# Value product of an attention step in one piece or in two halves of 256 columns

## The diff under test

The value product of a step is cut by columns: each of the four 512-column matmuls becomes two of 256 columns. The first four halves stay where the product was, the other four come at the end of the step, before the "O" event if there is one. Only the second part signals ScalarE.

```diff
@@ of_step
         if g >= PV_LAG:
-            yield ("PV", g - PV_LAG)
+            yield ("PV", g - PV_LAG, 0)
         yield ("ST", g, 2)
         yield from cut[1][0:1]
         yield ("ST", g, 3)
         yield from cut[1][1:2]
+        if g >= PV_LAG:
+            yield ("PV", g - PV_LAG, 1)
         if g % TPB == PV_LAG + 1 and g > TPB:
             yield ("O", g // TPB - 1)
@@ closing
-            yield ("PV", g)
+            for part in range(2):
+                yield ("PV", g, part)
@@ pv
-                _, g = event
+                _, g, part = event
                 ...
-                if kt == 0 and half:
-
-                    pe.wait_ge(s_pve, half)
-                pe.wait_ge(s_aread, a_turn["ST", g, 3] + 1)
+                if part == 0:
+                    if kt == 0 and half:
+
+                        pe.wait_ge(s_pve, half)
+                    pe.wait_ge(s_aread, a_turn["ST", g, 3] + 1)
+                cols = slice(part * QC // 2, (part + 1) * QC // 2)
                 for i in range(4):
-                    last = nc.tensor.matmul(banks[7][32 * i:32 * i + VW, :], v_all[:, p, kt, i // 2, :], probs[:, g % 4, i, :],
-                                            start=(kt == 0), stop=(kt == TPB - 1), tile_position=(0, 32 * i))
-                last.then_inc(s_pv, 1)
+                    last = nc.tensor.matmul(banks[7][32 * i:32 * i + VW, cols], v_all[:, p, kt, i // 2, :], probs[:, g % 4, i, cols],
+                                            start=(kt == 0 and part == 0), stop=(kt == TPB - 1 and part == 1), tile_position=(0, 32 * i))
+                if part:
+                    last.then_inc(s_pv, 1)
```

## The computation

```python
q, k, v = proj(wq, bq), proj(wk, bk), proj(wv, bv)      # 2 x 16 heads x 2048 x 16
q = q * cos + rotate_half(q) * sin                      # k likewise
scores = jnp.einsum('bhqd,bhkd->bhqk', q, k) / np.sqrt(HD)
attn = jax.nn.softmax(scores, axis=-1)
out = jnp.einsum('bhqk,bhkd->bhqd', attn, v)
...
x = _layernorm(x + out @ wo.T + bo)
x = _layernorm(x + ffn(x))     # top 3 of 12 experts, 256 -> 1024 -> 256, exact gelu
```

## The kernel as it stood

| quantity | value |
|---|---|
| median of three runs | 2647.91 us |
| profiled execution, its own time | 2658.26 us |
| its span | 2656.5 us |
| PE, DVE, ACT busy, whole span | 2373.0, 2129.9, 1787.0 us |
| maximum of 1024 columns on DVE, L951 | 1220 ns each, x1024; idle before it 237.5 us |
| exponential on ACT, L786 | 602 ns each, x2048; idle before it 344.5 us |
| PV matmul instruction, L621 | 605 ns each, x4096 |
| 1000 to 1300 us: PE, DVE, ACT busy | 282.78, 252.98, 231.16 us, granted clock 1.00 |
| 400 to 1400 us: S matmuls, four a step | x1368, so 342 steps of 2.92 us |

### Profiler output for the unedited kernel

One profiled execution on the slowest core, in us unless ns is written; L12 is line 12 of the kernel. 1 busy time (PEld: TensorE's weight loads), 2 busy tenths in 40 slices (PEclk: granted clock), 3 DMA queues, 4 the chain that ended last, 5 costly groups with the idle time before them and its releaser, 6 DMA issues.

```text
span 2656.5 us, 45646 instructions
## 1 busy us (share of the span) xinstructions
PE 2373.0 (89%) x15744; PEld 1429.2 (54%) x15744; DVE 2129.9 (80%) x3479; ACT 1787.0 (67%) x3527; POOL 524.1 (20%) x437
## 2 busy tenths in 40 slices
PE   7799999999999999999999998574599999999993
PEld 3443333333333333333333333263599999999993
DVE  7987888888888888888888885075589888898985
ACT  0017777777777777777777777331588888888881
POOL 1201011101101110110110100357222222322222
PEclk9959999999999999999999999675799999999996
DMA  1000000000000010000000000124555546545334
GB/s 66 20 0 1 1 1 1 1 1 1 1 1 1 1 33 1 1 1 1 1 1 1 1 1 1 36 96 154 162 153 134 137 115 166 136 120 150 87 57 141
DMA packets 85284, 131.68 MB, mean 50 GB/s; under 512 B 15648, under 2 KB 74400, under 8 KB 79008
## 3 DMA queue, kind: packets, MB, share of 16 engines
q1 hardware_dynamic: 63264, 101.21, 12.1%
q0 software_dynamic: 21888, 28.72, 5.7%
HBM read 164.52 MB, written 40.87 MB: 77 GB/s over the span
## 4 chain that ended last, share of the span: by engine, by line
PE 73%; ACT 9%; DVE 9%; POOL 4%; issue 4%; DMA 1%; SPq 0%; POOLq 0%; DVEq 0%; ACTq 0%
PE bank L621 19%; PE bank L609 19%; PE bank L723 13%; ACT probs L786 9%; PE wide L742 7%; PE bank L742 6%; POOL slots L496 3%; DVE mpart L951 3%; PE wide L584 3%; PE bank L570 2%; PE bank L595 2%; PE wide L708 1%; DVE qk L897 1%; DVE arena L894 1%; DVE arena L891 1%
## 5 line engine op out<-in xcount | busy, mean ns | idle before, releaser
L951 DVE TENSOR_REDUCE mpart<-wide 128x1 f32<-128x1024 f32 x1024 | 1213.8, 1220 | 237.5 <-PE wide L584 227.8
L786 ACT ACTIVATE probs<-bank 128x512 f32<-128x512 f32 x2048 | 1068.2, 602 | 344.5 <-PE bank L609 344.4
L584 PE MATMUL wide<-kq 48*128 48x512 f32 x2048 | 810.0, 470 | 15.4 <-DVE mpart L951 14.4
L609 PE MATMUL bank<-kq 50*128 50x512 f32 x2048 | 758.2, 450 | 60.9 <-ACT probs L786 46.2
L609 PEld LDWEIGHTS bank<-kq 50*128 50x128 f32 x2048 | 338.6, 186 | 694.8 <-ACT probs L786 554.5
L621 PE MATMUL bank<-probs,v_all 128*18 128x512 f32 x4096 | 545.5, 605 | 8.1 <-ACT part L771 8.1
L584 PEld LDWEIGHTS wide<-kq 48*128 48x128 f32 x2048 | 343.4, 189 | 84.1 <-DVE mpart L951 55.8
L723 PE MATMUL bank<-w_r,h_r 128*128 128x256 f32 x2880 | 384.2, 283 | 1.1 <-DVE arena L1135 1.1
L723 PEld LDWEIGHTS bank<-w_r,h_r 128*128 128x128 f32 x2880 | 362.5, 192 | 1.3 <-DVE arena L1135 1.3
L507 POOL DMA_INDIRECT acc<-arena,dest x120 | 193.8, 1615 | 547.8 <-DVE arena L1135 507.5
L437 POOL TENSOR_SCALAR big<-qk 128x512 f32<-128x512 f32 x32 | 47.8, 1495 | 1263.4 <-PE bank L595 1158.0
(11 more groups left out here) (152 smaller groups left out, 2087.6 us busy)
## 6 DMA issues: line engine op xcount, KB each, us to landing
v_all<-w_exp SPq DMA_DIRECT2D x120, 1024.0 KB
arena<-slots SPq DMA_DIRECT2D x60, 264.0 KB, 3.1
bdn_sb<-b_exp SPq DMA_DIRECT2D x60, 128.0 KB, 2.1
arena<-x_t SPq DMA_DIRECT2D x8, 512.0 KB, 3.6
v_all<-x SPq DMA_DIRECT2D x4, 1024.0 KB, 6.9
acc<-arena SPq DMA_DIRECT2D x4, 1024.0 KB, 4.8
v_all<-acc SPq DMA_DIRECT2D x4, 1024.0 KB, 9.9
out<-v_all SPq DMA_DIRECT2D x4, 1024.0 KB, 4.7
```

Of the source, the lines that this page charges most:

```text
L584: last = nc.tensor.matmul(dst[:, c * 512:(c + 1) * 512], kq[rows, p % 2, 0, q_at:q_at + P], kq[rows, p % 2, 1, k_at:k_at + 512], start=Tru ...
L609: nc.tensor.matmul(dst[:, :], kq[rows, p % 2, 1, kt * P:(kt + 1) * P], kq[rows, p % 2, 0, q_at:q_at + QC], start=True, stop=True).then_inc ...
L786: nc.scalar.activation(probs[:, g % 4, i, :], bank[:, :], ACT.Exp, scale=float(1.0 / np.sqrt(HD))).then_inc(s_aread, 1)
L951: nc.vector.tensor_reduce(mpart[:, chunk % 2, h, t % NQ, kh:kh + 1], wide[n % 2][:, :], X, ALU.max).then_inc(s_wread, 1)
```

## Timing with the edit

Change in run time: -4.2%.

The kernel with the cut product takes 2545.35 us (2540.41 to 2545.89). Its ratio to the kernel before is 0.9583, interval 0.9529 to 0.9636: 4.2% faster by the ratio of the means, and 105 us by the medians (2650.23 us for the kernel before in the runs beside it). The kernel before took 2645 to 2675 us over all runs of this study; its mean granted clock was 0.951 in the fastest of them and 0.936 in the slowest. The experiments are therefore judged by their ratios to the runs beside them and, since about 1% of such a ratio can come from this spread, also by the length of one pair of heads in the profile: 32 steps, from score matmul to score matmul, as the mean of the 14 inner pairs, which ran at a granted clock of 1.00. It is 93.8 us in the kernel before and 87.2 us in the kernel after; over 16 pairs that is 107 us.

A forecast was written before the change was run, and what follows sets the result against it. The limit was to pass from waits to TensorE: 2.22 us of work plus up to 0.40 for a second visit refills the 2.60 us step, so time stays about 2655 us (0.01 us a step more), range 2590 to 2730.

The forecast's parts named there:

- Step 1: Plain attention step: no engine full; waits loop through product 0.98, score matmul 0.44, exponential 0.61, score matmul 0.49 us; step 2.60.
- Step 2: Attention steps after the cut: the limit passes from the waits to TensorE, and both loops end near 2.6 us.
- Step 3: TensorE in a plain step: own work 2.22 us of 2.60, plus up to 0.40 for a second product visit, about 2.6.
- 0.13 + 0.09 + 0.18 = 0.40 us: Second product visit on TensorE: part not shrinking with columns, slower first pair behind it, slower last pair before it; an upper bound.
- The 0.42 us: TensorE, plain step: claimed length of the last score and maximum pair before the product, against 0.24 us behind another pair.
- the 0.09: Second product visit: claimed extra for the first pair after the product, 0.33 us against 0.24 behind another pair.
- Step 4: Steps with transposes: a loss of 0.1 us because TensorE is fuller; slowest case all 0.40 us in 208 steps, 2731 us.

## Afterwards

### Why the time fell 4.2% where no change was forecast

The prediction was wrong: it gave 2655 us, with a range of 2590 to 2730, and the kernel takes 2545.35 us, ratio 0.9583 (0.9529 to 0.9636).

**Main cause.** Before, a plain attention step was a loop that went through TensorE and ScalarE: the whole value product (0.98 us), the first score matmul behind it (0.44), its exponential (0.61), and the score matmul that waited for this bank (0.49), together with the hand-overs 2.60 us. While the product ran, no bank was filled. Cut in two halves with two pairs of matmuls between them, TensorE keeps both other engines fed and works without a hole, 2.44 us a step. That is 44 us over the 288 plain steps. In the other 224 steps, most of them with transposes, the old order put 0.6 us of transposes and 1 us of product together as one hole; these steps fell from a mean of 3.37 to 3.09 us, which is 62 us.

**Step 1, the loop: right.** The prediction said that no engine was full and that the loop product, score matmul, exponential, score matmul set the step. Exponentials of half the length, with everything on TensorE as it was, brought the uncut kernel from a median of 2670 us in the runs beside it to 2553.13 us (ratio 0.9577), and the cut kernel to 2541.24 us (0.9528, beside 0.9583 with full exponentials). The link mattered before and matters no longer. The traces, at a granted clock of 1.00, say the same: 32 steps fall from 93.8 to 88.0 us in the uncut kernel and from 87.2 to 86.9 in the cut one. Maxima of half the length on VectorE left a plain step of the uncut kernel at 2.60 us. The Trainium skill, "Perfetto Trace Analysis", section "Optimizing Scalar/DVE Operations", says that breaking up instructions may help where ScalarE or VectorE is not saturated but causes holes on other engines; here the engine that made the holes was TensorE, and breaking up its block was what helped.

**Step 2, that the limit passes to TensorE: right.** TensorE is busy 298.50 of 300 us, its score and maximum matmuls wait for nothing (idle time 0.0 us in 1000), and the chain of waits has no ScalarE left in plain steps. With the product in four parts, one behind each pair of a score and a maximum matmul, the kernel took 2928.7 us (ratio 1.0974): there only the cost is left. VectorE is close behind TensorE now: two maxima took 2.36 us before the change, of a step of 2.44. No run shortened the maxima of the cut kernel.

**Step 3, TensorE's own work and the price of a second visit to the product: wrong, and this decided the forecast.** The prediction summed TensorE's work before as 0.99 + 0.33 + 0.24 + 0.24 + 0.42 = 2.22 us, added "0.13 + 0.09 + 0.18 = 0.40 us" for the second visit, and came to about 2.6, the old step. The real work after is 2.44 us: 0.56 for a half product, 0.43 + 0.23 for two pairs of a score and a maximum matmul, twice. The 0.42 us was read off the one pair that started after a wait for ScalarE and then went straight into the product. It already held the slow start (the 0.09) that was added once more as the first pair behind the product. With the product in four parts the trace shows what it was: a pair alone takes 0.43 us, whether an idle stretch or a product stands before it, and a further pair in the same group adds 0.23. So by these rows I estimate TensorE's work before at 0.99 + 0.43 + 3 x 0.23 = 2.11 us (no trace shows it whole: the shortest uncut step in any run, with half exponentials, took 2.37 us), and a second visit at 0.13 + (0.43 - 0.23) = 0.33 us. The sum is the 2.44 that the trace has. The two errors of 0.11 and 0.07 us make 0.18 us a step, more than the whole gain of a plain step (0.15 us).

The rule of the Trainium skill, "TensorEngine Tiling (Array Packing)", section "Key Properties", that a change of tiling mode drains TensorE, agrees with this: the pairs use tiles of 64 rows, the product tiles of 32 columns, and each group of pairs shows a fixed extra of 0.20 us. No run here separates a drain from other causes of it.

**Step 4, the steps with transposes: wrong in sign.** The prediction saw a loss of up to 0.1 us there because TensorE is fuller. The 14 steps of each 32 that are longer than plain gained 0.28 us each. It had not asked what the new place does to them: the product no longer stands in one piece behind the transposes. With the product whole but moved to the end of the step the kernel took 2611.74 us (ratio 0.9811), its plain steps stayed at 2.60 us and the 14 others fell to 3.13. Most of the 62 us comes from the new place. Four steps of each 32 shrank most by the move. Three of them (by 0.43, 0.54 and 0.44 us) are the only ones that maxima of half the length shortened too (by 0.54, 0.53 and 0.52), so there VectorE had set the length. In the fourth (by 0.45) the product had waited until ScalarE had emptied its bank: 5.2 us of such waits in 1000 us before, none with the product moved. The other ten were not held by VectorE, as shorter maxima left them as they were.

**Ruled out.** Narrower matmuls are not the reason. With the halves back to back in the old place the kernel took 2657.3 us (ratio 0.9965, 0.9938 to 0.9993); sixteen matmuls of 256 columns held TensorE for 0.99 us, eight of 512 for 0.98. The clock isn't either: in both profiles it was granted at 0.50 for about the first 30 us of the attention steps and at 1.00 from 217 us to their end. It can add to the time of single runs, though. In the profile with the halves back to back it was 0.50 over the last 29 us of the attention, and the last pair of heads took 101.1 us where the kernel before took 90.8. What stays open is why the ten remaining steps gained: that one long hole costs more than two short ones fits them, but no run varied the length of the hole alone.

### What to carry to other kernels

When no engine is full, look for the longest block in which the producer feeds nobody, add the latencies around it into a loop, and see whether the buffers can bridge it: here three banks, each emptied in about half a microsecond, could not bridge 0.98 us plus the latencies behind it. Cut that block only as often as needed, since every piece pays its entry and exit again: two pieces gave 4.2%, four cost 9.7%. Price a return to another kind of matmul from a place that ran without a wait on both sides; a pair that had just waited already holds the start-up, and counting it again hid the whole gain from this forecast.

### What the runs showed of the hardware

The fp32 product over four column groups scales with its columns down to 128, with a fixed part of about 0.13 us: 0.98, 0.56 and 0.34 us for 512, 256 and 128 columns. It does not matter whether it is issued as 8 or 16 matmuls (0.98 and 0.99 us). A pair of score and maximum matmuls of 512 columns, on different rows of the array, costs 0.23 us inside a group but 0.43 us alone between two products: at that size standing alone costs nearly as much again as the work.

The granted clock can fall to its lower level (1.2 of 2.4 GHz) before the attention ends. In the last pair of heads no maximum matmuls are left for TensorE to make. In the uncut kernel with maxima of half the length the granted clock was 0.50 from 1618 to 1683 us, and this pair of heads took 108.2 us against 92.3 for the inner ones; in the profiled kernel before it stayed at 1.00 and the last pair took 90.8 us.
